# One pass for the first attention, and a spiking feed-forward that counts by five comparisons

## The diff under test

- The context rows of all batches are loaded at the start, in four DMAs behind those of x, into `g.ctx_rows`, and kept.
- The three parts of layer 0's attention become one block with one pass. A unit passes through the stages TURN, SCORE, WEIGH, JOIN, MIX and ADD, 1, 2, 5, 6, 7 and 8 steps behind its start; there is no hardware loop, every step is written out. The normalisation moves from DVE to ACT and is done once. The factors `nine` are made on POOL, for two tiles at a time, in every second step: a chain of four operations, two of them powers (exponents 0.5 and -1). The first and the last operation of the mix go to POOL too (`apart`, `both`, `mix`). One tanh of 256 columns replaces the two of 128, since the gate's half of the weights is halved beforehand.
- The feed-forward compares y with five thresholds instead of walking the neuron: y is constant over the five steps, so the number of spikes rises with y, and `spike_bars` finds on the host where. DVE adds up five comparisons, each of them reading y where TensorE left it. Levels, spike tiles, and TensorE's sum are gone; the normalisation moves to ACT; the projection comes one step earlier.
- The squares of the context rows move from `l0_mix` to ACT in `route_top2` of layer 1, behind its exponential.

The diff, cut: removed code is that of the functions above, and ScalarE's part of the attention is shown further down by its instructions.

```diff
...
                 sp.dma_start(g.x[:, tiles, :], io["x"][:, tiles, :]).then_inc(g.x_in[half], 16)
+            for i in range(NT // 8):
+                sp.dma_start(g.ctx_rows[:, i * 8:(i + 1) * 8, :], io["ctx"][i * 8:(i + 1) * 8].rearrange("n s d -> s n d")
+                             ).then_inc(g.ctx_rows_in[i], 16)
...
+    TURN, SCORE, WEIGH, JOIN, MIX, ADD = 1, 2, 5, 6, 7, 8
+    N2, EPS, SMOOTH = 2 * D, 1e-8, 9.0
+    ROOT, XS, AS, DEN = 4, 10, 6, slice(T, T + 1)
...
+            for t in range(SCORE, NT + MIX):
+                k = t - MIX
+                if 0 <= k < NT:
+                    pool.wait_ge(tanhed, k + 1)
+                    if k >= 2:
+                        pool.wait_ge(blended, k - 1)
+                    pool.tensor_tensor(apart[:, k % 2, :], xn[:, k % XS, :], h[:, k % 2, 0:D], ALU.subtract
+                                       ).then_inc(parted, 1)
+                    if k >= 2:
+                        pool.wait_ge(mixed, k - 1)
+                    pool.tensor_tensor(both[:, k % 2, :], xn[:, k % XS, :], h[:, k % 2, 0:D], ALU.add
+                                       ).then_inc(united, 1)
+                n = t - SCORE - 1
+                if 0 <= n < NT and n % 2:
+                    pair = n // 2
+                    v, r = norm[:, n - 1:n + 1], nine[:, n - 1:n + 1]
+                    pool.wait_ge(squared, n + 1)
+                    pool.tensor_tensor(v, v, consts[:, 0:1].broadcast_to([S, 2]), ALU.add).then_inc(rooted, 1)
+                    pool.wait_ge(rooted, pair * ROOT + 1)
+                    pool.tensor_tensor(v, v, consts[:, 1:2].broadcast_to([S, 2]), ALU.pow).then_inc(rooted, 1)
+                    pool.wait_ge(rooted, pair * ROOT + 2)
+                    pool.tensor_tensor(v, v, consts[:, 2:3].broadcast_to([S, 2]), ALU.add).then_inc(rooted, 1)
+                    pool.wait_ge(rooted, pair * ROOT + 3)
+                    pool.tensor_tensor(r, v, consts[:, 3:4].broadcast_to([S, 2]), ALU.pow).then_inc(rooted, 1)
+                if 0 <= k < NT:
+                    pool.wait_ge(blended, k + 1)
+                    pool.wait_ge(united, k + 1)
+                    if k >= 2:
+                        pool.wait_ge(added, k - 1)
+                    pool.tensor_tensor(mix[:, k % 2, :], blend[:, k % 2, :], both[:, k % 2, :], ALU.add
+                                       ).then_inc(mixed, 1)
...
+                n = t - TURN
+                if 0 <= n < NT:
+                    pe.wait_ge(normed, n + 1)
+                    if n >= 1:
+                        pe.wait_ge(copied, n)
+                    pe.transpose(pT[:, 0:T], xn[:, n % XS, :], g.ident[:, :]).then_inc(turned, 1)
+                n = t - SCORE
+                if 0 <= n < NT:
+                    pe.wait_ge(ctx_in[n % 4], n // 4 * 16 + 16)
+                    pe.wait_ge(copied, n + 1)
+                    if n >= 1:
+                        pe.wait_ge(leaked, n)
+                    pe.matmul(pS[0:S, 0:T], ctxT[:, n % 4, :], xT[:, n % XS, :], start=True, stop=True
+                              ).then_inc(scored, 1)
+                n = t - JOIN
+                if 0 <= n < NT:
+                    if n == 0:
+                        pe.wait_ge(g.weights_in["L0a"], 16 * len(g.loads["L0a"]))
+                        pe.wait_ge(halved, 3)
+                    if n >= 2:
+                        pe.wait_ge(based, n - 1)
+                    pe.matmul(pA[n % 2][:, 0:N2], xT[:, n % XS, :], g.w_l0[:, 0, :], start=True, stop=True
+                              ).then_inc(begun, 1)
+                    pe.wait_ge(num_copied, n + 1)
+                    if n >= 2:
+                        pe.wait_ge(summed, n - 1)
+                    pe.matmul(pB[n % 2][:, 0:N2], numT[:, n % 2, :], g.w_l0[:, 1, :], start=True, stop=True
+                              ).then_inc(joined, 1)
+                n = t - WEIGH
+                if 0 <= n < NT:
+                    pe.wait_ge(g.ctx_rows_in[n // 8], 16)
+                    pe.wait_ge(exped, n + 1)
+                    if n >= 2:
+                        pe.wait_ge(inverted, n - 1)
+                    pe.matmul(pN[n % 2][:, DEN], ex[:, n % 2, :], ones[:, :], start=True, stop=True)
+                    pe.matmul(pN[n % 2][:, 0:T], g.ctx_rows[:, n, :], ex[:, n % 2, :], start=True, stop=True
+                              ).then_inc(weighed, 1)
...
+            for t in range(SCORE, NT + ADD):
+                l, n, k, j, s = t - SCORE, t - WEIGH, t - MIX, t - JOIN, t - ADD
+                if s >= 0:
+                    dve.wait_ge(mixed, s + 1)
+                    dve.scalar_tensor_tensor(g.x[:, s, :], mix[:, s % 2, :], half_gate[:, 0:1], g.x[:, s, :], ALU.mult,
+                                             ALU.add).then_inc(added, 1)
+                if l < NT:
+                    dve.wait_ge(taken, l + 1)
+                    if l >= AS:
+                        dve.wait_ge(exped, l - AS + 1)
+                    dve.tensor_tensor(attn[:, l % AS, :], pS[0:S, 0:T], tenth[:, l % 2, :], ALU.max
+                                      ).then_inc(leaked, 1)
+                if 0 <= j < NT:
+                    dve.wait_ge(begun, j + 1)
+                    if j >= 2:
+                        dve.wait_ge(summed, j - 1)
+                    dve.tensor_tensor(za[:, j % 2, :], pA[j % 2][:, 0:N2], g.b_l0[:, :], ALU.add).then_inc(based, 1)
+                if 0 <= k < NT:
+                    dve.wait_ge(parted, k + 1)
+                    if k >= 2:
+                        dve.wait_ge(mixed, k - 1)
+                    dve.tensor_tensor(blend[:, k % 2, :], h[:, k % 2, D:N2], apart[:, k % 2, :], ALU.mult
+                                      ).then_inc(blended, 1)
+                if 0 <= j < NT:
+                    dve.wait_ge(joined, j + 1)
+                    dve.wait_ge(inverted, j + 1)
+                    dve.wait_ge(based, j + 1)
+                    if j >= 2:
+                        dve.wait_ge(tanhed, j - 1)
+                    dve.scalar_tensor_tensor(z[:, j % 2, :], pB[j % 2][:, 0:N2], rden[:, j:j + 1], za[:, j % 2, :],
+                                             ALU.mult, ALU.add).then_inc(summed, 1)
+                if 0 <= n < NT:
+                    dve.wait_ge(num_copied, n + 1)
+                    dve.reciprocal(rden[:, n:n + 1], pN[n % 2][:, DEN]).then_inc(inverted, 1)
+                if s >= 0:
+                    dve.wait_ge(added, s + 1)
+                    dve.bn_stats(g.bn6[:, s, :], g.x[:, s, :])
...
+    def fired(y):
+        level, count = np.float32(0), 0
+        for _ in range(SPIKES):
+            level = np.float32(DECAY) * level + y - np.float32(level > 1)
+            count += int(level > 1)
+        return count
+
+    bars = []
+    for k in range(1, SPIKES + 1):
+        low, high = 0, int(np.float32(4).view(np.int32))
+        while high - low > 1:
+            middle = (low + high) // 2
+            low, high = (low, middle) if fired(np.int32(middle).view(np.float32)) >= k else (middle, high)
+        bars.append(float(np.int32(low).view(np.float32)))
+    return bars
...
+    BARS, FIRST = spike_bars(), 3
+    TURN, HID, PROJ, COUNT, LAST, STATS = 1, 2, 3, 4, 5, 6
...
+                n = t - PROJ
+                if 0 <= n < UNITS:
+                    pe.wait_ge(squared, n + 1)
+                    if n >= 3:
+                        pe.wait_ge(late, (n - 2) * LATE)
+                    for i in range(2):
+                        for c in range(FC):
+                            start = c * T2 + i * T
+                            mm = pe.matmul(pY[n % 3][:, i * D:(i + 1) * D], sq[:, n % 2, start:start + T],
+                                           g.w_proj[:, c, :], start=(c == 0), stop=(c == FC - 1))
+                    mm.then_inc(projected, 1)
...
+            def above(n, k):
+
+                y, to = pY[n % 3][:, 0:T2], count[:, n % 2, k, :]
+                if k == 0:
+                    return dve.tensor_scalar(to, y, BARS[k], None, ALU.is_gt)
+                return dve.scalar_tensor_tensor(to, y, BARS[k], count[:, n % 2, k - 1, :], ALU.is_gt, ALU.add)
+
+            for t in range(UNITS + 2):
+                a, b, s = t, t - 1, t - 2
+                for i in range(FIRST):
+                    if a < UNITS:
+                        if i == 0:
+                            dve.wait_ge(projected, a + 1)
+                        else:
+                            dve.wait_ge(early, a * FIRST + i)
+                        above(a, i).then_inc(early, 1)
+                    if 0 <= b < UNITS:
+                        if i == 0:
+                            dve.wait_ge(early, b * FIRST + FIRST)
+                        else:
+                            dve.wait_ge(late, b * LATE + i)
+                        if i < LATE:
+                            above(b, FIRST + i).then_inc(late, 1)
+                        else:
```

(20 more changed lines are left out.)

473 lines of the change are left out of this document (143 added, 330 removed).

## The program it belongs to

```python
attn = leaky_relu(einsum('bsd,bqd->bsq', context, query), 0.1)      # 77 context rows
attn = attn / (sqrt(sum(attn * attn, over q) + 1e-8) + 1e-8)
a = softmax(swapaxes(attn, 1, 2) * 9, over s)
cat = concatenate([query, einsum('bqs,bsd->bqd', a, context)])
h = tanh(cat @ W_lin + b_lin);  g = sigmoid(cat @ W_gate + b_gate)
attention = query * g + h * (1 - g)
...
y = square(relu(x @ W_fc.T)) @ W_proj.T
# five steps: mem = 0.9 * mem + y - (old mem > 1);  spike = (mem > 1)
feed_forward = sum(spikes) / 5
```

## Baseline

| | us |
|---|---|
| three runs, median (lowest to highest) | 1677.17 (1665.26 to 1683.49) |
| the profiled run | 1670.84 |
| its span, first to last instruction | 1669.0 |

### Profiler output for the unedited kernel

How to read it: one execution, slowest core, us unless ns; L and a number is a source line. 1 busy time by engine, 2 the same in 40 slices (tenths; PEclk the granted TensorE clock), 3 DMA queues, 4 the chain that set the end, 5 groups by cost and what they waited for, 6 DMA issues and landing times. The chain is left out here.

```text
span 1669.0 us, 44433 instructions
## 1 busy us (share of the span) xinstructions
PE 1302.1 (78%) x15072; PEld 1027.0 (62%) x15072; DVE 977.5 (59%) x2958; ACT 703.3 (42%) x2047; POOL 645.6 (39%) x849
## 2 busy tenths in 40 slices
PE   4686878999982799599984688865999999953565
PEld 2465756777861798488863588853666667742332
DVE  6696993545557244476658699983444445567421
ACT  4763534555524233243343666641323333333321
POOL 0001422111103653555411799947444443100586
PEclk9978987999975899687786799985879989975798
DMA  3103000000010787111101466731000000050132
GB/s 94 24 17 100 28 1 11 9 7 6 4 52 1 224 246 199 47 44 37 36 8 51 127 191 189 195 91 38 20 18 21 17 16 10 3 177 4 29 43 34
DMA packets 106156, 102.98 MB, mean 62 GB/s; under 512 B 35696, under 2 KB 81584, under 8 KB 105232
## 3 DMA queue, kind: packets, MB, share of 16 engines
q1 hardware_dynamic: 91728, 78.91, 16.2%
q0 software_dynamic: 14272, 22.04, 6.4%
HBM read 79.71 MB, written 19.92 MB: 60 GB/s over the span
## 5 line engine op out<-in xcount | busy, mean ns | idle before, releaser
L962 DVE TENSOR_REDUCE a_nmax<-a_pS 128x8 f32<-128x616 f32 x128 | 102.2, 799 | 155.6 <-PE a_pS L806 148.8
L929 ACT ACTIVATE a_exT<-a_pST 77x2048 f32<-77x2048 f32 x64 | 120.0, 1875 | 75.1 <-PE a_pST L835 75.1
L983 DVE RECIPROCAL a_over<-a_pO 128x128 f32<-128x128 f32 x64 | 61.3, 958 | 127.6 <-issue 46.3
L791 POOL TENSOR_TENSOR a_kS<-a_kT,a_quad 128x308 f32<-128x308 f32 x64 | 44.9, 701 | 192.6 <-ACT a_xT L915 180.6
L830 PE MATMUL a_pST<-a_qT,a_kS 32*77 32x128 f32 x2048 | 115.8, 296 | 0.0
L806 PE MATMUL a_pS<-a_kS,a_qT 32*128 32x308 f32 x512 | 105.9, 492 | 6.0 <-POOL a_kS L791 3.8
L835 PE MATMUL a_pST<-a_nT,a_pick_s 32*77 32x128 f32 x2048 | 110.4, 287 | 0.0
L2268 DVE SCALAR_TENSOR_TENSOR m2e_rise<-m2e_second,m_parity,m2e_hid 128x512 f32<-128x512 f32 x71 | 100.8, 1420 | 0.0
L2220 PE MATMUL m2e_pY<-g_down,m2e_hT 128*128 x568 | 83.0, 290 | 18.6 <-issue 16.6
L849 PE MATMUL a_pO<-a_exT,a_own 77*32 77x128 f32 x2048 | 83.2, 276 | 11.6 <-issue 10.8
L2147 POOL DMA_INDIRECT m2e_xg<-rows,m_index x71 | 85.8, 1209 | 14.9 <-issue 14.7
(11 more groups left out here) (521 smaller groups left out, 3659.8 us busy)
## 6 DMA issues: line engine op xcount, KB each, us to landing
m2e_w_up<-in_up SPq DMA_DIRECT2D x71, 322.0 KB
m1e_w_up<-in_up SPq DMA_DIRECT2D x71, 256.0 KB
results<-m1e_y SPq DMA_DIRECT2D x71, 64.0 KB
results<-m2e_y SPq DMA_DIRECT2D x71, 64.0 KB
a_ctxT<-in_ctxT SPq DMA_DIRECT2D x64, 38.5 KB, 1.7
g_x<-in_x SPq DMA_DIRECT2D x2, 1024.0 KB, 6.6
g_down_swiglu<-in_down SPq DMA_DIRECT2D x2, 1024.0 KB, 8.2
g_down<-in_down SPq DMA_DIRECT2D x1, 2048.0 KB, 9.3
```

Source lines behind the costliest of these rows:

```text
L929: act.activation(exT[:, d.two, :].rearrange("s (q x) -> s q x", q=G), pST[0:S, :, :], ACT.Exp, scale=float(W) ** -0.5).then_inc(exped, 1)
L962: return dve.tensor_reduce(to, pS[:, :, 0:J * S].rearrange("p q (j s) -> p q j s", s=S), AX.X, ALU.max, negate=True).then_inc(maxed, 1)
L983: dve.reciprocal(over[:, :], pO[:, TOTAL]).then_inc(divided, 1)
```

## A guess before measuring

DVE was taken to bound both `l0_mix` and the feed-forward. Savings of 28.1 us (feed-forward) and 17.4 us (attention), 45.5 in all, gave a span of 1623.5, 1625.3 as device time, adjusted to 1628 us; range 1604 to 1650.

## Timing with the edit

The edit saved 2.5% of the run time.

| | before | after |
|---|---|---|
| median of ten runs (lowest to highest), us | 1678.20 (1664.15 to 1692.74) | 1632.23 (1623.51 to 1650.71) |
| profiled run, its span | 1670.84, 1669.0 | 1631.09, 1629.3 |
| attention, from 20.7 to | 144.4 | 124.5 |
| statistics, then feed-forward, to | 245.5 | 200.6 |

The ratio of the times is 0.9749, 95% interval 0.9709 to 0.9788: faster, by 2.5%. Forecast were 1628 us, and 1604 to 1650.

The account below looks back on a forecast made before the run.

Parts of the forecast that it names:

- The feed-forward's pace: Feed-forward, per pair: TensorE sets 3.73 us, with DVE at 2.7 us; upper bound 5.03, the pace of before.
- The feed-forward's length: Whole feed-forward: first square at 153.48, pairs at 3.73 us, drain, end at 217.4 against 245.5; 28.1 us saved.
- the fill: Feed-forward's start: first square ends at 155.4, pair 0's projection follows, third pair's first matmuls start near 157.2.
- The attention's mechanism: Layer 0's attention: waits close a loop over two steps through POOL's chain and `mix`, DVE and ACT; 17.4 us saved.
- The loop: Attention, two steps: 5.27 us plus 0.38 for two-column powers and 0.46 for a hold, 6.1; 3.05 us a step.
- the hold: Attention: DVE's addition into `g.x` waits for POOL's `apart`, between none and 0.92 us; 0.46 taken.
- The rest of the sum: Attention outside the 26 loop steps: 4 and 11.0 us at first, then 9.5, table load 1.3, end and barrier 1.2.
- No cost for squares and load: Context squares, 9.3 us, fit ACT's 17.80 us idle in layer 1's routing; the 1.26 MB load causes no delay.
- The held feed-forward: Rival in the feed-forward: POOL's square holds DVE's addition, 4.8 us a pair, 17 us more, 1645; chance 0.06.
- the half clock throughout: Rival: TensorE granted 0.5 in the whole feed-forward, 7.46 us a pair, 60 us more, 1688; chance 0.02.
- The longer loop: Rival in the attention: addition and blend both held, 0.92 us more for two steps, 12 us, 1640; chance 0.22.
- The shorter loop: Rival in the attention: 5.27 us for two steps, 1617; far end, chain hidden, TensorE's 2.1 a step, 1603; chance 0.23.

Follow-up runs that it names:

- `add_last`: Changed kernel with DVE's addition into g.x moved behind everything that follows it in the step; ratio 0.967, attention to 121.45 us, feed-forward 73.48 us.
- `att_only`: Changed kernel with the feed-forward of before, so only the attention and the place of the context squares are new; ratio 0.989, attention to 124.14 us.
- `squares_three`: Changed kernel computing the context rows' squares three times in layer 1's routing; one run, attention to 124.16 us, wait behind the routing 11.5 us longer.
- `ff_two_more`: Changed kernel with two unread comparisons more on DVE for each feed-forward pair; ratio 0.970, feed-forward 76.73 us.
- `short_orders`: Changed kernel with POOL's chain cut to two operations, addition last, tenth ahead of exponential, z ahead of blend; ratio 0.958, two steps 4.22 us.

## Looking back

### Why the prediction was right, and where it missed

**The feed-forward's pace: right.** The row of the changed kernel's POOL:

```profile
184.20 1.89 POOL L603 TENSOR_TENSOR f_sq<-f_act 128x1024 f32<-128x1024 f32 x1 [1.84 <-ACT f_act L548]
187.94 1.89 POOL L603 TENSOR_TENSOR f_sq<-f_act 128x1024 f32<-128x1024 f32 x1 [1.84 <-ACT f_act L548]
```

3.74 us where the earlier trace rows had 5.03. DVE's load is 3.73 - 1.20 = 2.53 against 2.7, and the addition is not held (0.47 us).

**The feed-forward's length: missed by 3.2 us**, 72.3 against 69.1. The step that failed is the fill ("the third pair's first matmuls start near 157.2", 8.9 us after the start; they start at 140.10, 11.8 after). The forecast read its fill off the kernel before, where the clock was 0.99 and 1.00 from 148.3 to 157.2 us; the changed kernel has 0.65 and 0.67 from 130 to 140 us. In `add_last`, with 1.00 from 128 us on, the stage is 2.6 us shorter than in the changed kernel and 0.6 longer than forecast: the missing term was the half clock of the fill.

**The attention's mechanism: right; its size: high.** Saved are 19.9 us, not 17.4. The loop is 5.70 for two steps, not 6.11. Mis-sized were the hold (0.20 for 0.46) and the chain (2.05 for 2.15: two columns cost 0.77 and 0.69 against 0.57 for one, inside the bounds). The hold rests on a rule that the rows bear out: DVE is held until POOL's instruction ends. But I took POOL's whole 0.46 for it, where most of DVE's own 0.33 lies in the same time. The page "SBUF — State Buffer" of the Trainium skill (section SBUF: two separate sides) calls this an exclusive lock, which the one that starts first keeps for its whole instruction. The trace agrees in that the addition ends behind POOL's `apart`; it costs 0.20 us here.

The rest of the sum: to the third chain's last power 19.8 us against 16.3 (the first three last powers are 5.42 and 5.88 us apart, not 4.4); 26 steps 74.0 against 79.3; the end 10.0 against 10.7. A fill that was put 3.5 us too short hid two thirds of the loop's error. The loop with `mix` is not yet there: the first `mix` starts at 37.29 us, and the addition behind it does not wait. The rows of ACT and TensorE in the fill show two other things:

```profile
28.90 1.28 ACT L361 ACT_TABLE_LOAD   x1
30.19 0.40 ACT L361 ACTIVATE a_ex<-a_attn,a_nine 77x128 f32<-77x128 f32 x1
...
32.36 1.06 PE L414 MATMUL a_pA<-g_w_l,a_xT 128*128 128x256 f32 x2
```

The first exponential had to wait for the first chain (to 29.86) and its table, with the next pair's squares queued behind it. And TensorE's matmuls are slow: this pair takes 1.06 us where it takes 0.60 at 39.81, and TensorE is busy without a gap from 33 to 36 us. The granted clock reads 1.00 there. In `att_only`, with the same attention, it reads 0.50 from 30 to 33.5 us, and the same pair takes the same 1.06 us: by their durations these matmuls ran at the lower level in both.

**No cost for squares and load: right**, by `squares_three`, and by an attention that starts at 20.7 as before.

**The total: near, by misses that cancel.** 28.1 + 17.4 = 45.5 was forecast at the next statistics; 44.8 came. The medians are 46.0 us apart. The profiled spans, though, are only 39.7 apart: behind the feed-forward the profiled run of the changed kernel loses 9.6 us in layer 2's attention, which the change does not touch, and gains and loses a little elsewhere. The windows of that stage, in the kernel before, in the changed one, and in `ff_two_more`:

```profile
672.04:871.45 199.41, 166.69 (x1448) 145.64 (x1449) 121.36 (x476) 78.94 (x296) 94.53 (x166) 0.78 0.13 35
```

```profile
625.75:834.74 208.99, 174.95 (x1449) 152.45 (x1449) 121.54 (x477) 78.89 (x296) 93.97 (x166) 0.74 0.12 33
```

```profile
627.72:818.38 190.66, 154.96 (x1448) 134.79 (x1449) 120.99 (x476) 78.48 (x296) 94.50 (x166) 0.84 0.14 36
```

The same instructions, the same busy time of DVE, ACT and POOL; TensorE is busy for 8.3 us more, at a lower granted clock. All fourteen kernels have this stage unchanged: in nine it took 190.7 to 200.9 us at 0.75 to 0.84, in five 206.8 to 211.6 at 0.73 to 0.75. `squares_three`, which differs from the changed kernel in its routing alone, took 198.4. So the 9.6 us are no cost of the change. What makes the clock fall there in one execution and not in another stays open.

**The rivals.** The held feed-forward and the half clock throughout did not come. The longer loop did not: the blend is 0.27 us in the steps with the chain, unheld. The shorter loop came halfway: 5.70 lies between its 5.27 and my 6.11. `short_orders` shows the pace of its far end, 2.1 a step, once the chain is off the path, though there the loop of one step holds it at least as much as TensorE.

### What to carry to other kernels

Where engines work in a fixed order, walk the loop over the steps: from a wait, through everything queued behind it, back to what feeds it. Do it for each waiting instruction (addition, exponential, a waiting `mix`), since taking one wait away leaves the next loop, 0.23 us shorter here. Shorten the piece that all loops share before moving anything: two instructions fewer in the chain gave 13.6 us, one instruction moved ahead of it cost 9.6. And compare stages, not spans: a stage with unchanged code moved by 21 us from one kernel's profile to another's.
